# Three stages of a transformer layer pair in one block, with the next stage's loads, splits and first norms beside the last batch of the stage ahead

**Trace summary.** How to read it: one execution, slowest core, us unless ns; L and a number is a source line. 1 busy time by engine, 2 the same in 40 slices (tenths; PEclk the granted TensorE clock), 3 DMA queues, 4 the chain that set the end, 5 groups by cost and what they waited for, 6 DMA issues and landing times. The chain is left out here.

```text
span 2543.6 us, 44268 instructions
## 1 busy us (share of the span) xinstructions
PE 2394.3 (94%) x16068; PEld 1911.5 (75%) x16068; DVE 1355.5 (53%) x2713; ACT 994.5 (39%) x1985; POOL 983.2 (39%) x806
## 2 busy tenths in 40 slices
PE   5999999999995799999999999998589999999999
PEld 4788888888884577777777777776478888888887
DVE  5354554454454677776777777776433333323332
ACT  3232232232230576766676666665312111111211
POOL 0031431332331576766676666764022112202200
PEclk9999999999997899999999999999799999999999
DMA  5201101101101656564555556553501100110100
GB/s 167 76 17 58 41 27 47 41 33 41 41 27 62 214 167 188 169 202 154 185 171 181 161 179 187 166 167 113 182 17 50 50 16 33 49 49 0 49 33 17
DMA packets 133377, 243.69 MB, mean 96 GB/s; under 512 B 13228, under 2 KB 17468, under 8 KB 133200
## 3 DMA queue, kind: packets, MB, share of 16 engines
q1 hardware_dynamic: 133200, 241.39, 29.8%
HBM read 216.17 MB, written 25.20 MB: 95 GB/s over the span
## 5 line engine op out<-in xcount | busy, mean ns | idle before, releaser
L968 POOL TENSOR_TENSOR at_bias<-at_bias,at_mask 128x512 f32<-128x512 f32 x512 | 590.5, 1178 | 311.4 <-DMA at_bias<-in_fside_Bx16xSxS 273.9
L494 ACT ACTIVATE L_hid<-L_turn,L_b1c 128x512 f32<-128x512 f32 x256 | 176.4, 689 | 955.9 <-PE L_turn L290 950.8
L662 DVE CAST L_hh<-L_hid 128x512 fp32r<-128x512 f32 x256 | 122.6, 479 | 761.3 <-PE L_acc L762 721.9
L288 PE MATMUL L_turn<-L_xth,L_w1h 128*128 128x512 f32 x1024 | 404.4, 395 | 7.7 <-ACT L_hid L494 5.4
L760 PE MATMUL L_acc<-L_w2h,L_hh 128*128 128x512 f32 x1024 | 403.0, 394 | 8.5 <-DVE L_hl L664 8.5
L289 PE MATMUL L_turn<-L_xth,L_w1l 128*128 128x512 f32 x1024 | 400.5, 391 | 0.0
L290 PE MATMUL L_turn<-L_xtl,L_w1h 128*128 128x512 f32 x1024 | 400.5, 391 | 0.0
L762 PE MATMUL L_acc<-L_w2l,L_hh 128*128 128x512 f32 x1024 | 400.1, 391 | 0.0
L761 PE MATMUL L_acc<-L_w2h,L_hl 128*128 128x512 f32 x1024 | 400.1, 391 | 0.0
L999 ACT ACTIVATE at_bias<-at_bias,at_neg_top 128x512 f32<-128x512 f32 x512 | 362.9, 713 | 1.0 <-DVE at_neg_top L1122 0.9
L1122 DVE CUSTOM_DVE_ANT_0 at_bias<-at_score,at_bias 128x512 f32<-128x512 f32 x512 | 332.6, 684 | 51.1 <-PE at_score L1276 27.3
(11 more groups left out here) (209 smaller groups left out, 3031.6 us busy)
## 6 DMA issues: line engine op xcount, KB each, us to landing
at_bias<-in_fside_Bx16xSxS SPq DMA_DIRECT2D x256, 512.0 KB, 3.8
L_xin<-in_x SPq DMA_DIRECT2D x8, 1024.0 KB, 5.4
L_xres<-in_x SPq DMA_DIRECT2D x8, 1024.0 KB, 5.5
at_xin<-x_scratch SPq DMA_DIRECT2D x8, 1024.0 KB, 6.7
at_xres<-x_scratch SPq DMA_DIRECT2D x8, 1024.0 KB, 6.5
L_xin<-x_scratch SPq DMA_DIRECT2D x8, 1024.0 KB, 5.5
L_xres<-x_scratch SPq DMA_DIRECT2D x8, 1024.0 KB, 5.5
x_scratch<-L_xres SPq DMA_DIRECT2D x7, 1024.0 KB, 4.3
```

Source lines behind the costliest of these rows:

```text
L288: nc_mm = pe.matmul(out, ah, bh, start=i == 0, stop=False)
L494: nc.scalar.activation(hid[m % 2][:, :], turn[m % 2][:, :], func, bias=b1c[:, m:m + 1]).then_inc(h_act, 1)
L968: nc.gpsimd.tensor_tensor(tile, tile, mask[:, m % TT, :], ALU.add).then_inc(masked, 1)
```

**Old kernel.**

| what | value |
|---|---|
| median of 3 runs | 2548.05 us (2542.47 to 2548.43) |
| the profiled execution: own time, span | 2545.35 us, 2543.6 us |
| TensorE matmul busy | 2394.3 us, 94% |
| VectorE busy | 1355.5 us, 53% |
| ScalarE busy | 994.5 us, 39% |
| GpSimd busy | 983.2 us, 39% |
| mean granted clock of TensorE | 0.973 of full speed |
| GpSimd mask add on 128x512 (line 968) | 512 of them, 1178 ns each |

**Task.**

```python
def _L0_cond_ref(x, vol, w1, b1, w2, b2, pd_w, pd_b, vqc_w, pu_w, pu_b, q_scale, ln_g, ln_b):
    ffn_out = x + jax.nn.gelu(x @ w1 + b1, approximate=False) @ w2 + b2
    p = jnp.clip(x @ pd_w + pd_b, -10.0, 10.0)
    q_out = _vqc((jax.nn.sigmoid(p) * PI).reshape(-1, N_Q), vqc_w).reshape(B, T, N_Q)
    xq = x + (q_out @ pu_w + pu_b) * jnp.abs(q_scale)
    out = jnp.where((vol > 0.5)[:, None, None], xq, ffn_out)
    return _layernorm(out) * ln_g + ln_b

def _L1_cond_ref(src, src_mask, timestep, attention_bias, W_ada, b_ada, Wq, bq, Wk, bk, Wv, bv, Wo, bo, W1, b1, W2, b2, g2, beta2):
    emb = jax.nn.silu(_sin_emb(timestep)) @ W_ada + b_ada
    scale, shift = jnp.split(emb[:, None, :], 2, axis=-1)
    x = _ln(src) * (1.0 + scale) + shift
    q, k, v = (heads(x @ W + b) for W, b in ((Wq, bq), (Wk, bk), (Wv, bv)))
    scores = q @ k.T / math.sqrt(HEAD_DIM) + attention_bias
    probs = jax.nn.softmax(jnp.where(src_mask, -jnp.inf, scores), axis=-1)
    x = x + ((probs @ v) @ Wo + bo)
    h = _ln(x) * g2 + beta2
    return x + _gelu2(h @ W1 + b1) @ W2 + b2
```

**Modification.** All three stages stand in one block, and their buffers are placed at fixed byte offsets, so that a buffer of the next stage can lie on bytes that the stage ahead no longer reads. The eight PSUM banks are shared.

- Beside the last batch of stage 1 the attention weights for keys, queries and values, x of batch 0, the mask and the first bias tiles are loaded, split and masked, and x is transposed between the last down products. The output weights are split in blocks 1 to 4 of attention's first batch.
- The two norms of stage 1's last batch move into the start of attention and its first batch: statistics on VectorE, scaling on ScalarE, gain and offset on GpSimd. The store of this batch moves to block 8 of that batch.
- The norm of stage 3's first batch is made in blocks 1 to 7 of attention's last batch, and its x is transposed in blocks 7 and 8, as that of a next batch is. Three chunks of stage 3's weights are loaded and mostly split in blocks 8 to 15.
- The output product of attention's last batch stands between the second and the third up product of stage 3.
- Splits go by quarters of a chunk, ScalarE and VectorE in turn; the later chunks of stage 3 are split at steps 4, 5, 7, 9 and 11 of its first batch.

```diff
+class Memory:
+    def at(self, start, name, shape, dtype=F32):
+        with ExitStack() as ctx:
+            if start:
+                ctx.enter_context(self.nc.sbuf_tensor(f"before_{name}", [P, start], U8))
+            return ctx.enter_context(self.nc.sbuf_tensor(name, shape, dtype))
...
+W1H, W1L = 0, 32 * KB
+W2H, W2L = 64 * KB, 96 * KB
+XTH, XTL, XRES = 128 * KB, 136 * KB, 144 * KB
+XIN, W_PASS, ROWS = 152 * KB, 160 * KB, 168 * KB
...
+    EARLY = 2 if l0 else 3
+    SPLITS = {m: m + EARLY for m in range(CH - EARLY)} if l0 else {4: 3, 5: 4, 7: 5, 9: 6, 11: 7}
...
+        def split(c, k):
+            if k == 0:
+                act.wait_ge(w_in[c], 16)
+            nc.scalar.activation(chunks[c][1][:, k, :], passing[c][:, k, :], ACT.Copy).then_inc(w_hi, 1)
...
-                    if not last:
-                        turn_in(b + 1, 2 * half, True)
-                        turn_in(b + 1, 2 * half + 1, True)
+                    for k in (2 * half, 2 * half + 1):
+                        if not last:
+                            turn_in(b + 1, k, True)
+                        elif l0:
+                            turn_in(b + 1, k, True, x_after, x_ready)
                     down(b, FT - 2 + half, first)
...
+    EARLY_HI = {10: ((0, 0), (0, 1)), 11: ((0, 2), (0, 3)), 13: ((1, 0), (1, 1), (1, 2), (1, 3)), 14: ((2, 0), (2, 1)),
+                15: ((2, 2), (2, 3))}
+    EARLY_LO = {11: ((0, 0), (0, 1)), 12: ((0, 2), (0, 3)), 14: ((1, 0), (1, 1)), 15: ((1, 2), (1, 3))}
...
+        def ahead():
+            sp.wait_ge(s0["turned"], B * KT)
+            load_weights(0)
+            sp.wait_ge(s0["ada_mm"], 2)
+            load_weights(1)
...
+            sp.dma_start(xin[:, :, :], rows(scratch["x1"][0])).then_inc(x_in, 16)
+            for i in range(2):
+                load_bias(0, 0, i)
+            sp.wait_ge(w_lo, 1)
+            load_weights(2)
...
@@ gpsimd @@
+        f0["run"]()
+        pool.wait_ge(consts_in, 16 * len(consts))
+        for m in range(3):
+            add_mask(0, m)
+        f0["last_rstd"](0)
+        for i in range(TT):
+            f0["last_norm"](0, i)
+        add_mask(0, 3)
+        each_pair(pool, body)
+        f1["run"]()
...
@@ scalar @@
+        f0["run"](beside)
+        act.wait_ge(consts_in, 16 * len(consts))
+        nat_hi_of(0, 0, 0, gen)
+        act.wait_ge(bq_set, 1)
+        nat_hi_of(0, 0, 1, ctx_ps)
+        values(0, 0, 0, gen)
+        for i in range(TT):
+            f0["last_norm"](0, i)
+        for i in range(1, TT):
+            values(0, 0, i, (gen, ctx_ps)[i % 2])
...
@@ vector @@
+        f0["run"](beside)
+        nat_lo_of(0, 0, 0, gen)
+        nat_lo_of(0, 0, 1, ctx_ps)
+        f0["last_stats"](0)
+        f0["last_shift"](0)
+        for j in range(GROUP):
+            scores(0, 0, j)
...
+                if first and m in (2, 3):
+                    for k in (2 * m - 4, 2 * m - 3):
+                        split(3, k)
+                if first and m == 1:
+                    f0["last_stats"](1)
+                if first and m == 2:
+                    f0["last_shift"](1)
+                if last and m == 1:
+                    f1["first_stats"]()
+                if last and m == 2:
+                    f1["first_shift"]()
...
@@ tensor @@
+        f0["run"](x_after=xin, x_ready=lambda: pe.wait_ge(x_in, 16))
+        pe.wait_ge(s0["xt_lo"], B * KT + KT)
+        pe.wait_ge(s0["up_added"], B * TT)
+        for query in range(2):
+            pe.wait_ge(w_lo, query + 1)
+            project(0, 0, query, ALL, (gen, ctx_ps)[query])
+        pe.wait_ge(w_lo, 3)
+        for i in range(TT):
+            if i < 2:
+                pe.wait_ge(nat_lo, i + 1)
+            else:
+                pe.wait_ge(v_out, i - 1)
+            values(0, i, ALL, (gen, ctx_ps)[i % 2])
+        pe.wait_ge(s0["y_out"], B * TT)
+        scores(0, 0, True)
...
+        def after(m):
+            if m == 1:
+                for i in range(TT):
+                    if i >= 2:
+                        pe.wait_ge(o_out, (B - 1) * TT + i - 1)
+                    output(B - 1, i, ALL, (gen, ctx_ps)[i % 2])
...
+        each_pair(pe, body)
+        context(B - 1, (B - 1) % 2, BLOCKS - 1, False)
+        f1["run"](beside=after, x_ready=x_ready)
...
-        ffn_stage(nc, keep, t, consts, scratch, True, scratch["x1"])
-        attention_stage(nc, keep, t, scratch)
-        ffn_stage(nc, keep, t, consts, scratch, False, out)
+        first = ffn_stage(nc, ctx, mem, banks, small, keep, t, consts, scratch, True, scratch["x1"])
+        last = ffn_stage(nc, ctx, mem, banks, small, keep, t, consts, scratch, False, out)
+        middle = attention_stage(nc, ctx, mem, banks, small, keep, t, scratch, first, last)
+        block = ctx.enter_context(nc.Block())
...
+        @block.tensor
+        def _(pe):
+            middle["tensor"](pe, first["tensor"](pe), last["tensor"](pe))
```

More of the change, by code:

```diff
@@ new lines, in ffn_stage @@
+    at = lambda start, n, s, d=F32: mem.at(start, f"{L}_{n}", s, d)
+    sem = lambda n: ctx.enter_context(nc.semaphore(f"{L}_{n}"))
+    w1h, w1l = at(W1H, "w1h", [P, FT // TT, KT, TT * P], F32R), at(W1L, "w1l", [P, FT // TT, KT, TT * P], F32R)
+    w2h, w2l = at(W2H, "w2h", [P, FT, D], F32R), at(W2L, "w2l", [P, FT, D], F32R)
+    xin, xres, w_pass = at(XIN, "xin", [P, TT, D]), at(XRES, "xres", [P, TT, D]), at(W_PASS, "w_pass", [P, TT, D])
+    xth, xtl = keep.xth, keep.xtl
+    hid = [at(HIDDEN + i * 2 * KB, f"hid{i}", [P, S]) for i in range(2)]
@@ new lines, in ffn_stage @@
+    chunks = []
+    for c in range(FT // TT):
+        cut = slice(c * TT * P, (c + 1) * TT * P)
+        chunks.append((w1.rearrange("(k p) n -> p k n", p=P)[:, :, cut], w1h[:, c, :, :], w1l[:, c, :, :]))
+        chunks.append((w2[cut, :].rearrange("(m p) n -> p m n", p=P), w2h[:, c * TT:(c + 1) * TT, :], w2l[:, c * TT:(c + 1) * TT, :]))
+    CH = len(chunks)
+    w_in = [sem(f"w_in{c}") for c in range(CH)]
+    EARLY = 2 if l0 else 3
+    SPLITS = {m: m + EARLY for m in range(CH - EARLY)} if l0 else {4: 3, 5: 4, 7: 5, 9: 6, 11: 7}
@@ new lines, in ffn_stage, with load_chunk, on_sync, wait_tiles @@
+    AHEAD = 0 if l0 else 1
+    if l0:
+        passing = [(w_pass, xres)[c % 2] for c in range(CH)]
+    else:
+        passed = [at(W2H + (24, 8, 24)[c] * KB, f"passing{c}", [P, TT, D]) for c in range(EARLY)]
+        passing = passed + [(xres, w_pass)[c % 2] for c in range(EARLY, CH)]
+    x_count = lambda b: (b - AHEAD) * KT
+    def load_chunk(sp, c):
+        sp.dma_start(passing[c][:, :, :], chunks[c][0]).then_inc(w_in[c], 16)
+    def on_sync(sp):
+        def wait_tiles(b, n):
+            if l0:
+                sp.wait_ge(affine_done, b * 2 * TT + TT + n)
+            else:
+                sp.wait_ge(y_out, b * TT + n)
+        def store(b):
+            wait_tiles(b, TT)
+            sp.dma_start(rows(out[b]), xres[:, :, :]).then_inc(stored, 16)
+        def load_x(b):
+            sp.dma_start(xin[:, :, :], rows(x_src[b])).then_inc(x_in, 16)
+        def batch(b, first, last, ahead=None):
+            if not last and (l0 or not first):
+                sp.wait_ge(turned, x_count(b) + KT)
+                load_x(b + 1)
+            if l0 and last:
+                ahead()
+            if not first:
+                store(b - 1)
+                sp.wait_ge(stored, b * 16)
+            else:
+                sp.wait_ge(w_lo, CH)
+            sp.dma_start(xres[:, :, :], rows(x_src[b])).then_inc(xres_in, 16)
+            if l0 and first:
+                setup.load_wada(sp, 1)
+                setup.store_rows(sp)
+            if l0:
+                sp.dma_start(ada_row[:, :, :].rearrange("p a n -> p (a n)"),
+                             scratch["ada"][b].partition_broadcast(P)).then_inc(ada_in, 16)
+        def start(ahead):
+            def body(b, first, last):
+                batch(b, first, last, ahead)
+            setup.load_ident(sp)
+            load_x(0)
+            load_chunk(sp, 0)
@@ L380, in _ @@
             for dst, src in consts:
                 sp.dma_start(dst, src).then_inc(consts_in, 16)
-            for c, (src, _, _) in enumerate(chunks[1:], 1):
+            for c in range(1, CH):
                 if c >= 2:
                     sp.wait_ge(w_lo, c - 1)
-                sp.dma_start(passing[c % 2][:, :, :], src).then_inc(w_in[c % 2], 16)
-                if l0 and c == 1:
+                load_chunk(sp, c)
+                if c == 1:
                     setup.load(sp)
-            if l0:
-                sp.wait_ge(w_lo, CH - 1)
-                setup.load_wada(sp, 0)
@@ L409, in wait_tiles, with early @@
[L409 to L417, removed]
-            each_batch(sp, body)
+            sp.wait_ge(w_lo, CH - 1)
+            setup.load_wada(sp, 0)
+            each_batch(sp, body)
+        def early(part):
+            if part == 0:
+                sp.dma_start(xin0[:, :, :], rows(x_src[0])).then_inc(x_in, 16)
+            elif part == 1:
```

(208 more changed lines are left out.)

1522 lines of the change are left out of this document (729 added, 793 removed).

**Predicted.** The prediction took TensorE to set the time, with removable idle time at the two stage borders. From 2548 us it took off 84 us and added 10 us given back in attention: 2474 us, range 2454 to 2497.

**Outcome.** Change in run time: -2.9%.

The changed kernel takes 2474.14 us (median of 4 runs, 2467.16 to 2474.96) against 2546.35 us before (4 runs): ratio 0.9712, 95% interval 0.969 to 0.9734, 72.2 us less.

What follows compares the result with a forecast made beforehand.

Steps and rivals of the forecast that it cites:

- TensorE sets the time, and the gain lies at the borders: Whole kernel: TensorE is busy almost without a break inside each stage, so removable time lies at the two borders between stages.
- The first border: Stage 1 to attention: of 51.1 us before the first value product, 24 matmuls and 16 transposes stay; 41.7 us go.
- The second border: Attention to stage 3: of 48.5 us, 33.6 go; with 8.5 us of waits in stage 3's first batch, 42.1 us.
- the term for stage 3's first batch: Down products of stage 3's first batch: 8.5 us of waiting behind vector work queued with weight splits should go.
- The price in attention: Attention's first and last batches take three norms, 24 GpSimd passes of 28 us; a third reaches TensorE, 10 us given back.
- the judgement by averages: Attention: GpSimd, VectorE and ScalarE, busy 474, 508 and 466 of 700 us, each have room for their share of the norms.
- The sum: Whole kernel: 84 us removed at the borders and in stage 3's first batch, 10 us given back in attention.
- The way to be slower: Every attention batch (116 us) slowed a tenth by placement or queues, giving back 93 us, 2557 us; chance of slower 0.03.

**Why the time came out as forecast although two of its steps did not.**

The main cause of the 72.2 us is preparation that left TensorE idle at the two borders between stages and now runs beside the last batch of the stage ahead, or, for stage 1's last norms, beside the start of attention. With attention's preparation alone put back behind stage 1 the kernel took 2503.2 us, with stage 1's last norms alone put back in front of attention 2501.3, with stage 3's preparation alone put back 2489.9; with all three put back 2535.7 us against 2474.1 with the change, so 61.5 us return although one block, the byte placement and the quarter splits stayed. What is left to the kernel before (2546.35 in the runs with the change, 2545.24 beside this one) is about 10 us. By the trace of that run the largest gain that stays is in stage 3's first batch: it takes 12.8 us less than before there too, and TensorE waits for no weight split in it. The later chunks of these weights are split in quarters and at other steps in that run as well. The other stretches of the two traces differ by up to 8.4 us either way. One block, placement, quarters and steps were not undone one by one.

- **TensorE sets the time, and the gain lies at the borders: right.** After the change the first key product follows the last down product at 0.23 us, and the first up product follows the last context product without idle time.
- **The first border, 41.7 us forecast: right.** The first value product starts 41.6 us earlier than before. The forecast took the stretch from the last product of one stage to the first of the next that had no early partner, and took off the matmuls and transposes that had to stay. The transposes took less than the 3.9 us put down for them (8 of them in 1.04 us), and a wait of 1.56 us beside them, which the forecast did not have, took up the difference; that the two nearly cancel is luck.
- **The second border, 42.1 us forecast: too small.** The border itself came out as forecast (37.7 us, against 37.5 with the 3.9 us of transposes counted in attention). The step that failed is the term for stage 3's first batch, put at the 8.5 us that TensorE waited there for VectorE behind weight splits. That batch lost 15.5 us against the pace after the change. The other 7.0 us were TensorE's clock, which the forecast put at nothing. In the kernel before, 30 matmuls of the batch took about 0.63 us of busy time each instead of 0.39: 10 behind the idle border, 7 behind a wait of 3.02 us and 13 behind one of 5.49 us. That is about 2.3 us behind the border and 4.4 behind the two waits. The granted clock was 0.50 for 4.5 us behind the border, 1.00 for the next 28 us of matmuls and 0.91 over the first 86 us as a whole; now it is 1.00 over 90 us. The Trainium skill, "TensorE: Matmul & The Clock Gate", Part 1, says that the throttled state is the default and that activity releases it; the trace agrees.
- **The price in attention, 10 us forecast: too small.** The step that failed is the judgement by averages: GpSimd, VectorE and ScalarE were busy for 474, 508 and 466 of 700 us, so each was given room, and a third of the norms' GpSimd passes was put down as the price. The moved weight splits and the waits around the transposes were put at nothing. Attention's first batch gave back 5.4 us and its last 14.8 us; 3.9 of these 20.2 the forecast had counted at the second border, as transposes. With stage 3's preparation put back behind attention all of the 14.8 us went. The work did not fall on an average stretch:
  - Blocks 0 to 3 of the last batch lost 1.6 us; 1.3 of it is a wait of TensorE for VectorE, whose queue has 3 us of the norm's statistics ahead of the addition that frees the bank.
  - Blocks 4 to 7 lost 3.8 us. Their 16 mask adds (1.18 us each) and 8 passes of the norm (about 1.3 us) are some 29 us for GpSimd, where the blocks took 26.7; it was busy for 30.26 of 30.57 us, and VectorE waited 5.7 us for masks in them.
  - Blocks 8 to 11 lost 4.6 us. With the weight loads and splits alone moved behind attention they still took 26.7 us, with x, norm and transposes behind it too 22.0. So this loss belongs to stage 3's x: its 16 transposes are 2.6 us of TensorE's busy time, and TensorE waits 2.2 us ahead of two groups of them.
  - Blocks 12 to 15 lost 4.8 us. With the early loads and splits moved behind attention they took 21.3 us instead of 25.7. The trace has the splits in VectorE's and ScalarE's queues ahead of copies and exponentials that TensorE waits for: two splits hold VectorE for 3.27 us from 1713.61, and TensorE then waits 1.72 us for a copy behind them.
  - In blocks 8 to 15 the clock was 0.94 and 0.87 of full speed, which at their lengths is at most 1.6 and 3.3 us of these losses (estimated from the two rows).
- **The sum, 84 - 10 us: right by errors that nearly cancel.** Stage 3's transposes counted once, in attention's last batch, the first border gained 41.7 us, the second with stage 3's first batch 53.2 instead of 46.0, and attention gave back 20.2 instead of 13.9. One error is 7.2 us, the other 6.3. That the median (2474.14 us) meets the forecast of 2474 to a fraction of a microsecond is luck; the fastest and the slowest run lie 7.8 us apart.
- **The way to be slower, that placement or queues slow every attention batch by a tenth: did not come.** Attention's batches 1 to 6 took 694.2 us before and 690.7 after, and with stage 3's preparation late the last batch took its old 99.55 us in the new placement.

What stays open: how the 3.8 us lost in blocks 4 to 7 divide. With GpSimd's passes there cut to 8 of 512 columns VectorE's waits for masks fell from 5.7 to 0.3 us, and 1.2 of the 2.2 us lost up to block 7 came back; in block 7 one VectorE copy was held for 7.07 us, and the four blocks took 34.4 us. Open too is most of the 5.4 us lost in attention's first batch: with stage 1's last norms put in front of attention 1.6 us came back, in a stretch where the clock was 0.97 instead of 1.00.

**What to carry to other kernels.**

Price a stage border from the last product of one stage to the first product of the next that must wait, and take off the products that stay. Price each wait, at the border or inside a batch, together with the matmuls at the low clock behind it: here two waits of 8.5 us in all cost about 4.4 us more. Price the work that moves into a running stage by the blocks in which its instructions stand and by the engine that they load there, not by a mean over the stage: an engine with a third of its time free can still be full for four blocks. Early loads and splits paid here by a small margin (4.4 us lost beside the last batch, 8.5 us of idle time and 2.7 us at the low clock spared; 6.1 us by the medians), and an in-order queue can hang a one-microsecond step of a norm behind twelve mask adds.

**What the runs showed of the hardware beyond what was expected.**

- A VectorE copy from SBUF to SBUF, 128x512 in float32, took 0.43 to 1.45 us in the changed kernel's 32 cases and 7.07 us once while GpSimd ran fourteen adds on SBUF tiles one after the other; it ended 0.3 us after the last of them. The Trainium skill, "SBUF — State Buffer", Who interferes with whom, says that VectorE's copies in a 2-port mode and GpSimd contend for a shared port pair and that the second to come waits for the whole instruction. The trace agrees that the copy was held; here it was held over several instructions of GpSimd, not over one. That this copy runs in such a mode no run here shows.
- In attention's last batch, behind waits of TensorE of 0.51, 0.34, 1.72 and 0.50 us within 6 us, the granted clock was 0.55 from 1720.58 to 1727.85 us: the 12 score matmuls that take 0.97 us took 1.65. By that clock the stretch cost about 3 us (an estimate) on top of the waits.
- In stage 3's first batch before the change, the granted clock was 1.00 for 28 us of matmuls; behind the wait of 3.02 us that followed, 7 matmuls took about 0.63 us each instead of 0.39.
